# Inverse square roots of norms 1 and 2 as a power on GpSimd, and another order of work between norms 1 and 3

## Chip, cores and metric

One Trainium2 chip; the kernel runs on 8 cores, each with 4 of the 32 sequences. The time is device microseconds of the slowest core. Engines: PE is TensorE (its weight loads apart, as PEld), DVE is VectorE, ACT is ScalarE, POOL is GpSimd, SP issues the DMAs.

## What is computed

Four residual steps on x (32 sequences of 128 tokens, 128 wide), each behind a layer norm:

```python
x = x + _L0_xattn_ref(_layernorm(x), ctx, 32, ...)   # scores q.k, top 32 of 128, softmax, values
x = x + _L0_ffn_ref(_layernorm(x), Win, ...)         # per channel: 64 small MLPs of 16 hidden
x = x + _L1_xattn_ref(_layernorm(x), ctx, ...)       # own norm inside; 16 heads of 64
x = x + _L1_ffn_ref(_layernorm(x), Wg, ...)          # 8 experts, 2 chosen per token, hidden 512, Gelu

def _layernorm(x, axis=-1, eps=1e-05):
    return (x - mean) / jnp.sqrt(var + eps)
```

The texts number the norms by the kernel's n: n=0 before the first attention, n=1 before the small MLPs, n=2 before the second attention (two layer norms in a row, folded into one: scale 1 + eps, and eps squared), n=3 before the experts.

## The kernel before

Each core holds its 4 sequences as one tile x of 128 x 512 (tokens on partitions) and works on it in two halves, p = 0 and p = 1, of two sequences each. All engines have one program written out by hand in its order; they meet by semaphores only, and an engine that waits holds everything behind it in its own order.

A norm goes like this. DVE takes moments (`moments` L948, L950; `aggregate` L952, L955), which gives mean and variance in `mv`. For n = 0, 1 and 2, ACT takes the square root (`deviation` L744, L747, with `eps` as bias), DVE the reciprocal (L967), and DVE subtracts and scales (`apply` L961, L976, tile `xn`). For n = 3, POOL does the inverse root as a power instead (`invert` L286: L290 adds eps into `var`, L292 raises to -0.5 into `rstd`), and DVE waits for that. PE then transposes `xn` (`turn_x` L384, L389), and ACT copies the result from PSUM (`copy_x` L755, `copy_x_c` L845).

The square root needs another table in ACT than Exp, so ACT loads tables by dummy activations (`table` L740, L742): Sqrt at its start, Exp before the first softmax, Sqrt again behind `copy_fill(3)` (L822), Exp again behind `copy_fill(15)` (L860), and Gelu before the experts.

Fills. The keys and values of the second attention need only the context, so PE computes them in 16 pieces, `fill(f)` (L391; keys f = 0 to 7, L405, values f = 8 to 15, L408), put where it would wait otherwise. They use two PSUM banks in turn: fill f waits for ACT's copy of fill f-2 (`copy_fill` L750, L753). Before the change, `fill(10)` stands between the two transposes of norm 1, `fill(11)` between the hidden sums of the small MLPs (L493) and their output product (L500), and 12, 13, 14 ahead of norm 2's first transposes, `fill(15)` behind them.

Experts' weights. Each weight is split into two float16 parts. POOL scales it in place (L295, L298), rounds it (L313, L316) and subtracts (L319, L322): six steps an expert. For experts 1 and 3, ACT does the rounding (`upper_w1` L759, `upper_w2` L763), and POOL only scales and subtracts: four steps (L300, L302, L304). POOL's order before: expert 0, then the output bias of the small MLPs (`add_bias`, L347), experts 1, 2 and the scaling of 3, then the gate's product (L358), and, once norm 2 is applied (L360), the rest of 3 and all of 4. Experts 5, 6 and 7 come in single steps between the units (L363 to L378).

Units. The second attention runs in 16 half-steps u. PE makes scores (L551), DVE their maxima (L1104), ACT the exponentials (L873), DVE the reciprocal of the sums (L1112), POOL multiplies by it (L373), PE transposes (L562), DVE copies (L1119), PE multiplies by the values (L576). The projection (L593) and x's update (L1134) follow. POOL's `invert(0)` for norm 3 stands before u = 12, `invert(1)` behind all steps. Before the loop, PE forms the queries (L520, L530), which ACT and DVE copy (L865, L1123, L1127).

The experts then run on PE (L599 to L601 and L643 to L645), with Gelu and rounding on ACT (L922, L936) and the subtraction of the rounded hidden values on DVE (L1215).

Of the kernel before, what the change touches and what calls it, by code (L numbers as in the profile page):

```python
# [26 lines left out]
P = 128  # L27
# [51 lines left out]
def build(nc, t, out):  # L79
    with ExitStack() as ctx:  # L80
        def sb(name, shape, dt=F32):
            return ctx.enter_context(nc.sbuf_tensor(name, shape, dt))
# [28 lines left out]
        var = sb("var", [P, J])  # L111
        eps = sb("eps", [P, 2])
        scrap = sb("scrap", [P, 2])
# [117 lines left out]

        E_A, E_L = 1, 5
        NF = CH + 2 * J
# [39 lines left out]
        def _(pool):  # L273
            own = Own(pool, pool_own)
            own.did(pool.memset(power[:, :], -0.5))
            pool.memset(eps[:, 0:1], LN_EPS)
            pool.memset(eps[:, 1:2], LN_EPS * LN_EPS).then_inc(eps_ok, 1)
            pool.wait_ge(ld_wa, 16)
# [6 lines left out]

            def invert(p):  # L286

                s = slice(JP * p, JP * (p + 1))
                pool.wait_ge(var_d, p + 1)
                own.did(pool.tensor_scalar(var[:, s], mv[:, s, 1], 1.0, LN_EPS, ALU.mult, ALU.add))  # L290
                own.after()
                pool.tensor_tensor(rstd[:, s], var[:, s], power[:, :], ALU.pow).then_inc(rstd_d, 1)  # L292

            def scale_w1(e):
                return own.did(pool.tensor_scalar(w1raw[:, e, :], w1raw[:, e, :], float(W1SCALE), 0.0, ALU.mult, ALU.add))  # L295
# [3 lines left out]

            def lower(e, one, two):  # L300
                own.after(one)
                pool.tensor_tensor(w1lo[:, e, :], w1raw[:, e, :], w1hi[:, e, :], ALU.subtract)  # L302
                own.after(two)
                pool.tensor_tensor(w2lo[:, e, :], w2raw[:, e, :], w2hi[:, e, :], ALU.subtract).then_inc(e_split, 1)  # L304

            def split_steps(e):
                pool.wait_ge(ld_e[e], 32)
                one = scale_w1(e)
                yield
                two = scale_w2(e)  # L310
                yield
                own.after(one)
                three = own.did(pool.tensor_scalar(w1hi[:, e, :], w1raw[:, e, :], 1.0, 0.0, ALU.mult, ALU.add))  # L313
                yield
                own.after(two)
                four = own.did(pool.tensor_scalar(w2hi[:, e, :], w2raw[:, e, :], 1.0, 0.0, ALU.mult, ALU.add))  # L316
                yield
                own.after(three)
                pool.tensor_tensor(w1lo[:, e, :], w1raw[:, e, :], w1hi[:, e, :], ALU.subtract)  # L319
                yield  # L320
                own.after(four)
                pool.tensor_tensor(w2lo[:, e, :], w2raw[:, e, :], w2hi[:, e, :], ALU.subtract).then_inc(e_split, 1)  # L322
                yield
# [18 lines left out]
            own.after()  # L342
            add_bias(boA[:, :], J, bias_a)
            for e in range(E_A):
                split_expert(e)

            add_bias(blk(rows, R_BOUT), 2 * J, bias_b)  # L347
            pool.wait_ge(ld_e[1], 32)
            pool.wait_ge(e_hi, 2)
            one = scale_w1(1)  # L350
            lower(1, one, scale_w2(1))
            split_expert(2)
            pool.wait_ge(ld_e[3], 32)
            pool.wait_ge(e_hi, 4)
            one = scale_w1(3)
            two = scale_w2(3)
            pool.wait_ge(tg_ok, 1)
            gated = own.did(pool.tensor_scalar(boC[:, :], blk(rows, R_BC), tgate[:, 0:1], 0.0, ALU.mult, ALU.add))  # L358

            pool.wait_ge(xn_ok, 3 * J)  # L360
            lower(3, one, two)
            split_expert(4)
            last = split_last()  # L363
            for u in range(2 * UNITS):
                if u == 4:
                    own.after(gated)
                    add_bias(boC[:, :], 3 * J, bias_c)

                if u == 12:
                    invert(0)  # L370
                pool.wait_ge(c_rec, u + 1)
                pv = pr[:, u % 4, :].rearrange("p (a n) -> p a n", n=P)
                pool.tensor_tensor(pv, pv, prec[:, u % 4, :].unsqueeze(2).to_broadcast([P, 4, P]),  # L373
                                   ALU.mult).then_inc(c_norm, 1)
                if u != 11:
                    next(last, None)
            for _ in last:
                pass  # L378
            invert(1)


        @block.tensor
        def _(pe):
# [7 lines left out]
            def fill(f):  # L391

                b = bank(FILL[f % 2])
                if f == 0:
                    pe.wait_ge(ld_wk, 16)
                if f == CH:
                    pe.wait_ge(ld_wv, 16)
                if f >= 2:

                    pe.wait_ge(f_copy, f - 1)  # L400
                else:

                    pe.wait_ge(a_kc, 2)
                if f < CH:
                    pe.matmul(b, blk(wk, f), ctxT[:, :], start=True, stop=True).then_inc(f_mm, 1)  # L405
                else:
                    j, half = divmod(f - CH, 2)
                    pe.matmul(b, blk(ctxT, j), wv[:, N * half:N * (half + 1)], start=True, stop=True).then_inc(f_mm, 1)  # L408
# [71 lines left out]
            turn_x(1, 0, bank(TURN[0]))  # L480
            fill(10)
            turn_x(1, 1, bank(TURN[1]))
# [7 lines left out]
            for h in range(PE_H):  # L490
# [3 lines left out]
                          stop=(h == PE_H - 1)).then_inc(b_mac, 1)  # L494
            fill(11)

            pe.wait_ge(b_g, 1)
            for p in range(2):
# [3 lines left out]
                ins.then_inc(b_o, 1)  # L502
            fill(12)
            fill(13)
            fill(14)
            turn_x(2, 0, bank(TURN[0]))
# [232 lines left out]
        def _(act):  # L739
# [3 lines left out]

            def deviation(n, p, eps_col, scale=1.0):  # L744
                js = slice(JP * p, JP * (p + 1))
                act.wait_ge(var_ok, 2 * n + p + 1)
                act.activation(std[:, js], mv[:, js, 1], ACT.Sqrt, bias=eps[:, eps_col:eps_col + 1],  # L747
                               scale=scale).then_inc(std_ok, 1)

            def copy_fill(f):  # L750
                act.wait_ge(f_mm, f + 1)
                dst = kT[:, f, :] if f < CH else vC[:, f - CH, :]
                act.activation(dst, bank(FILL[f % 2]), ACT.Copy).then_inc(f_copy, 1)  # L753
# [14 lines left out]
            table(ACT.Sqrt)  # L768
            deviation(0, 0, 0)
            deviation(0, 1, 0)  # L770
            copy_x(0, 0)
# [49 lines left out]
            copy_fill(3)  # L821
            table(ACT.Sqrt)  # L822
            copy_fill(4)
            copy_pa(1)
            copy_fill(5)
            deviation(1, 0, 0)
            copy_fill(6)
            copy_fill(7)
            deviation(1, 1, 0)
            copy_fill(8)  # L830
            copy_fill(9)
            copy_x(1, 0)
            upper_w1(1)
            copy_fill(10)
            copy_x(1, 1)
# [13 lines left out]

            upper_w1(3)  # L850
            upper_w2(3)
            copy_fill(11)
            copy_fill(12)
            deviation(2, 0, 1, 1.0 + LN_EPS)
            copy_fill(13)
            copy_fill(14)
            copy_x_c(0)
            deviation(2, 1, 1, 1.0 + LN_EPS)
            copy_fill(15)
            table(ACT.Exp)  # L860

# [28 lines left out]
            for c in range(2, CH - 2):  # L890
                copy_q(c)
                if c == 3:
                    copy_x_c(1)
            exps(0)
            exps(1)
# [48 lines left out]
        def _(dve):  # L944
# [15 lines left out]

            def apply(p, n, invert=True):  # L961

                js = PAIRS[p]
                s = slice(js[0], js[-1] + 1)
                if invert:
                    dve.wait_ge(std_ok, 2 * n + p + 1)
                    own.did(dve.reciprocal(rstd[:, s], std[:, s]))  # L967
                    dve.wait_ge(var_ok, 2 * n + p + 1)
                if n >= 1:

                    dve.wait_ge(turned, J * (n - 1) + JP * (p + 1))
                own.after()
                if not invert:
                    dve.wait_ge(var_d, p + 1)
                for j in js:
                    dve.tensor_scalar(blk(xn, j), blk(x, j), mv[:, j, 0:1], rstd[:, j:j + 1], ALU.subtract,  # L976
                                      ALU.mult).then_inc(xn_ok, 1)
# [50 lines left out]
            def update_a(p):  # L1028
# [11 lines left out]
                moments(js)  # L1040
                aggregate(js, var_ok)

# [42 lines left out]
            def statistics(p):  # L1085
                dve.wait_ge(x_b, p + 1)
                moments(PAIRS[p])
                aggregate(PAIRS[p], var_ok)

# [48 lines left out]
            def norm_d(p):  # L1138

                aggregate(PAIRS[p], var_d)  # L1140
                yield
                dve.wait_ge(rstd_d, p + 1)
                apply(p, NORM_D, invert=False)

# [214 lines left out]
```

## Time and profile before

| | |
|---|---|
| time, median of 3 runs | 134.54 us (134.44 to 134.64) |
| the profiled execution | 134.51 us, its span 132.7 us |
| spans of the 8 cores | 132.1 to 132.7 us |
| granted clock of TensorE | 0.999 to 1.000 of full |
| PE busy | 124.2 us, 94% of the span |
| ACT busy | 103.5 us, 78% |
| DVE busy | 91.2 us, 69% |
| POOL busy | 59.7 us, 45% |

The slices give an engine's busy share in tenths, each slice a fortieth of the span (3.3 us). The chain of waits follows the work that ended last back to its releasers: start, length, engine, tile, line, and how many instructions. The timelines give start, length, engine, line, operation, tiles and shapes, the count, and in brackets the idle time of the engine just before, and what ended it. A busy PE is not PE at its peak, and POOL's spans are rough.

### The profile page before, as it was taken

To read this page: it belongs to the slowest core of one execution; us is meant where nothing else is said; L and a number is where in the kernel's file an instruction comes from. 1 tells how busy PE (TensorE), PEld (TensorE's weight loads), DVE (VectorE), ACT (ScalarE), POOL (GpSimd) and SP (SyncE) were. 2 spreads that over 40 slices of the span, in tenths; PEclk is the share of its full clock that TensorE was granted. 3 is DMA by queue.
4 is the path that set the end of the run, shared out by engine and by line. 5 is a ranking of instruction groups with operands and counts; after the bars stand their busy time and mean duration, and the time that the engine had idled before them with its cause. 6 is when DMAs were issued, how large, how long until landed. Compare 5 with 4: busy or idle time off the path is not lost.

```text
span 132.7 us, 3230 instructions; the slowest of 8 cores (132.1 to 132.7 us)
## 1 busy us (share of the span) xinstructions
PE 124.2 (94%) x1150; PEld 94.7 (71%) x1150; DVE 91.2 (69%) x285; ACT 103.5 (78%) x294; POOL 59.7 (45%) x77
## 2 busy tenths in 40 slices
PE   6998989979999999889999969999999999999992
PEld 2364534346436677768888848999899999989992
DVE  0729995669563698757768886487657896656783
ACT  4158996889489583977888984899979999988950
POOL 1051509679918996999797979101100000000000
PEclk9999999999999999999999999999999999999999
DMA  4870299999300000000000000000000000100001
GB/s 111 159 279 2 39 280 341 298 306 344 143 0 0 0 0 0 7 0 2 5 2 0 5 0 0 0 5 0 0 5 0 5 2 0 40 7 0 5 0 40
DMA packets 4352, 8.07 MB, mean 61 GB/s; under 512 B 616, under 2 KB 1392, under 8 KB 4336
## 3 DMA queue, kind: packets, MB, share of 16 engines
q1 hardware_dynamic: 4336, 7.86, 19.8%
q8 instruction: 9, 0.15, 0.5%
q14 instruction: 7, 0.06, 0.1%
HBM read 7.60 MB, written 0.26 MB: 59 GB/s over the span
## 4 chain that ended last, share of the span: by engine, by line
PE 70%; POOL 12%; DVE 6%; ACT 6%; issue 4%; DVEq 0%; POOLq 0%; ACTq 0%
POOL pr L373 7%; PE ps L643 6%; PE ps L645 5%; PE ps L644 5%; PE ps L599 5%; PE ps L600 5%; PE ps L601 5%; PE ps L413 4%; PE ps L408 4%; PE ps L593 4%; PE ps L493 4%; PE ps L576 3%; PE ps L562 3%; PE ps L520 3%; PE ps L551 3%
## 5 line engine op out<-in xcount | busy, mean ns | idle before, releaser
L873 ACT ACTIVATE pr<-ps,nmax 128x128 f32<-128x128 f32 x64 | 22.6, 373 | 6.1 <-DVE nmax L1104 6.1
L922 ACT ACTIVATE kT<-ps,cols_sb 128x256 f32<-128x256 f32 x44 | 17.2, 474 | 2.3 <-PE ps L601 2.0
L373 POOL TENSOR_TENSOR pr<-pr,prec 128x512 f32<-128x512 f32 x16 | 16.6, 1038 | 3.8 <-DVE prec L1112 3.7
L601 PE MATMUL ps<-xhi,w1lo 128*128 128x256 f16 x64 | 17.4, 273 | 0.0
L600 PE MATMUL ps<-xlo,w1hi 128*128 128x256 f16 x64 | 17.4, 272 | 0.0
L599 PE MATMUL ps<-xhi,w1hi 128*128 128x256 f16 x64 | 17.4, 272 | 0.0
L1215 DVE TENSOR_TENSOR kT<-kT 128x1024 f16<-128x1024 f32 x10 | 12.2, 1225 | 6.3 <-ACT kT L936 6.3
L643 PE MATMUL ps<-w2hi,kT 128*128 128x128 f16 x88 | 15.3, 219 | 0.1
L645 PE MATMUL ps<-w2hi,kT 128*128 128x128 f16 x88 | 15.3, 219 | 0.0
L644 PE MATMUL ps<-w2lo,kT 128*128 128x128 f16 x88 | 15.3, 219 | 0.0
L1104 DVE TENSOR_REDUCE nmax<-ps 128x4 f32<-128x512 f32 x16 | 10.8, 677 | 5.7 <-PE ps L551 5.7
L1119 DVE COPY pts<-ps 128x512 f32<-128x512 f32 x16 | 11.0, 685 | 4.6 <-PE ps L562 4.6
L873 ACT ACTIVATION_READ_ACCUMULATOR pr<-ps,nmax 128x1 f32 x64 | 13.6, 213 | 0.0
L936 ACT ACTIVATE kT<-kT 128x1024 f16<-128x1024 f32 x11 | 11.6, 1057 | 0.7
L562 PE MATMUL ps<-wa_sb,pr 128*128 128x128 f32 x64 | 10.2, 282 | 1.9 <-POOL pr L373 1.9
L562 PEld LDWEIGHTS ps<-wa_sb,pr 128*128 128x128 f32 x64 | 7.0, 141 | 4.3 <-POOL pr L373 3.6
L551 PE MATMUL ps<-kT,qT 64*128 64x128 f32 x128 | 9.3, 285 | 0.0
L551 PEld LDWEIGHTS ps<-kT,qT 64*128 64x128 f32 x128 | 7.8, 187 | 1.8 <-issue 1.5
L643 PEld LDWEIGHTS ps<-w2hi,kT 128*128 128x128 f16 x88 | 8.7, 99 | 0.5 <-issue 0.3
L1231 DVE SCALAR_TENSOR_TENSOR vA<-ps,gw,vA 128x128 f32<-128x128 f32 x28 | 8.5, 344 | 0.7 <-PE ps L645 0.7
L1215 DVE TENSOR_TENSOR vC<-vC 128x1024 f16<-128x1024 f32 x5 | 6.1, 1224 | 4.2 <-ACT vC L936 4.2
L405 PE MATMUL ps<-ctxT_sb,wk_sb 128*128 128x512 f32 x16 | 8.2, 606 | 0.7 <-ACT kT L753 0.7
(148 smaller groups left out, 326.4 us busy)
## 6 DMA issues: line engine op xcount, KB each, us to landing
w1raw<-w SPq DMA_DIRECT2D x8, 256.0 KB, 7.6
w2raw<-w SPq DMA_DIRECT2D x8, 256.0 KB, 8.1
wk_sb<-wk SPq DMA_DIRECT2D x1, 512.0 KB, 6.7
wv_sb<-wv SPq DMA_DIRECT2D x1, 512.0 KB, 5.4
wq_sb<-wq SPq DMA_DIRECT2D x1, 512.0 KB, 7.8
wo_sb<-wo SPq DMA_DIRECT2D x1, 512.0 KB, 11.0
wa_sb<-wa SPq DMA_DIRECT2D x2, 192.0 KB, 4.9
rows_sb<-rows SPq DMA_DIRECT2D x1, 320.0 KB, 7.0
```

The lines of the kernel that those rows point to most:

```text
L373: pool.tensor_tensor(pv, pv, prec[:, u % 4, :].unsqueeze(2).to_broadcast([P, 4, P]), ALU.mult).then_inc(c_norm, 1)
L551: ins = pe.matmul(blk(bank(2 * (n % 2) + e), a), qT[r, 4 * g + a, P * j:P * (j + 1)], kT[r, 4 * g + a, P * j:P * (j + 1)], start=True, sto ...
L562: ins = pe.transpose(blk(bank(PT[u % 2]), a), blk(pr[:, u % 4, :], a), ident)
L599: pe.matmul(dst, wh, ah, start=True, stop=False)
L600: pe.matmul(dst, wh, al, start=False, stop=False)
L601: return pe.matmul(dst, wl, ah, start=False, stop=True)
L643: pe.matmul(result(s, i), hh, w2hi[:, e, w], start=(c == 0), stop=False)
L644: pe.matmul(result(s, i), hh, w2lo[:, e, w], start=False, stop=False)
L645: ins = pe.matmul(result(s, i), hl, w2hi[:, e, w], start=False, stop=(c == HC - 1))
L873: ins = act.activation(blk(pr[:, u % 4, :], a), blk(bank(u % 4), a), ACT.Exp, scale=-1.0, bias=nmax[:, u % 4, a:a + 1], accum_out=psums[:, ...
L922: act.activation(hid[s % 3][:, c, :], bank(L1[c])[:, 0:HALF], ACT.Gelu, scale=1.0 / W1SCALE, bias=cols[:, C_MB1 + k:C_MB1 + k + 1]).then_i ...
L1215: dve.tensor_tensor(hlo[s % 3], hid[s % 3], hhi[s % 3], ALU.subtract).then_inc(d_hlo, 1)
```

## The change

Norms 1 and 2 get their inverse root from POOL as norm 3 does: `invert(n, p, scale, add)` runs on POOL behind the moments, DVE waits for it in `apply`, and ACT's `deviation` is left for norm 0 alone. ACT's second loads of Sqrt and Exp go.

The order of work changes with it. On POOL: norm 1's inverses stand first, then the small MLPs' bias, experts 0 and 1, norm 2's inverses, the gate's product, and behind norm 2 experts 2 and 3; experts 4 to 7 come between the units and behind them, norm 3's inverses staying where they were. ACT now rounds the weights of experts 1, 2 and 3: expert 2's between the copies of fills 10 to 12, expert 3's behind the copies of the queries, just before the first exponentials. On PE, `fill(10)` moves to where `fill(11)` was, and fills 11 to 14 stand together ahead of norm 2's first transposes. The values are filled by half first and then by sequence; all keys and values are as they were.

```diff
-        E_A, E_L = 1, 5
+        E_A, E_L = 2, 4
...
-            def invert(p):
+            def invert(n, p, scale=1.0, add=LN_EPS):
                 s = slice(JP * p, JP * (p + 1))
-                pool.wait_ge(var_d, p + 1)
-                own.did(pool.tensor_scalar(var[:, s], mv[:, s, 1], 1.0, LN_EPS, ALU.mult, ALU.add))
+                pool.wait_ge(var_d, 2 * (n - 1) + p + 1)
+                own.did(pool.tensor_scalar(var[:, s], mv[:, s, 1], scale, add, ALU.mult, ALU.add))
                 own.after()
                 pool.tensor_tensor(rstd[:, s], var[:, s], power[:, :], ALU.pow).then_inc(rstd_d, 1)
...
+            MADE = (1, 2, 3)
             def split_steps(e):
                 pool.wait_ge(ld_e[e], 32)
+                if e in MADE:
+                    pool.wait_ge(e_hi, 2 * MADE.index(e) + 2)
                 one = scale_w1(e)
                 yield
                 two = scale_w2(e)
                 yield
+                if e in MADE:
+                    own.after(one)
+                else:
...
                 pool.tensor_tensor(w1lo[:, e, :], w1raw[:, e, :], w1hi[:, e, :], ALU.subtract)
...
             add_bias(boA[:, :], J, bias_a)
+            invert(1, 0)
+            invert(1, 1)
+            add_bias(blk(rows, R_BOUT), 2 * J, bias_b)
             for e in range(E_A):
                 split_expert(e)
-            add_bias(blk(rows, R_BOUT), 2 * J, bias_b)
-            pool.wait_ge(ld_e[1], 32)
-            pool.wait_ge(e_hi, 2)
-            one = scale_w1(1)
-            lower(1, one, scale_w2(1))
-            split_expert(2)
-            pool.wait_ge(ld_e[3], 32)
-            pool.wait_ge(e_hi, 4)
-            one = scale_w1(3)
-            two = scale_w2(3)
+            invert(2, 0, 1.0 + LN_EPS, LN_EPS * LN_EPS)
+            invert(2, 1, 1.0 + LN_EPS, LN_EPS * LN_EPS)
             pool.wait_ge(tg_ok, 1)
             gated = own.did(pool.tensor_scalar(boC[:, :], blk(rows, R_BC), tgate[:, 0:1], 0.0, ALU.mult, ALU.add))
             pool.wait_ge(xn_ok, 3 * J)
-            lower(3, one, two)
-            split_expert(4)
+            for e in range(E_A, E_L):
+                split_expert(e)
             last = split_last()
...
                 if u == 12:
-                    invert(0)
+                    invert(NORM_D, 0)
...
             for _ in last:
                 pass
-            invert(1)
+            invert(NORM_D, 1)
...
-                    j, half = divmod(f - CH, 2)
+                    half, j = divmod(f - CH, J)
                     pe.matmul(b, blk(ctxT, j), wv[:, N * half:N * (half + 1)], start=True, stop=True).then_inc(f_mm, 1)
...
             turn_x(1, 0, bank(TURN[0]))
-            fill(10)
             turn_x(1, 1, bank(TURN[1]))
...
-            fill(11)
+            fill(10)
             pe.wait_ge(b_g, 1)
...
-            fill(12)
-            fill(13)
-            fill(14)
+            for f in range(11, 15):
+                fill(f)
             turn_x(2, 0, bank(TURN[0]))
             fill(15)
...
             copy_fill(3)
-            table(ACT.Sqrt)
             copy_fill(4)
             copy_pa(1)
-            copy_fill(5)
-            deviation(1, 0, 0)
-            copy_fill(6)
-            copy_fill(7)
-            deviation(1, 1, 0)
-            copy_fill(8)
-            copy_fill(9)
+            for f in range(5, 10):
+                copy_fill(f)
             copy_x(1, 0)
             upper_w1(1)
-            copy_fill(10)
             copy_x(1, 1)
             upper_w2(1)
...
-            upper_w1(3)
-            upper_w2(3)
+            copy_fill(10)
+            upper_w1(2)
             copy_fill(11)
+            upper_w2(2)
             copy_fill(12)
-            deviation(2, 0, 1, 1.0 + LN_EPS)
             copy_fill(13)
             copy_fill(14)
             copy_x_c(0)
-            deviation(2, 1, 1, 1.0 + LN_EPS)
             copy_fill(15)
-            table(ACT.Exp)
...
                 if c == 3:
                     copy_x_c(1)
+            upper_w1(3)
+            upper_w2(3)
             exps(0)
...
-            def apply(p, n, invert=True):
+            def apply(p, n):
...
+                if n == 0:
+                    dve.wait_ge(std_ok, p + 1)
                     own.did(dve.reciprocal(rstd[:, s], std[:, s]))
...
+                else:
+                    dve.wait_ge(rstd_d, 2 * (n - 1) + p + 1)
+                    dve.wait_ge(var_d, 2 * (n - 1) + p + 1)
+                    own.after()
                     dve.wait_ge(turned, J * (n - 1) + JP * (p + 1))
```

## Rows read from the trace of the kernel before

**Rows 1.** page, PE's busy tenths in 40 slices of 3.3 us

```profile
PE   6998989979999999889999969999999999999992
```

**Rows 2.** chain of waits, 18 to 28 us: start, length, what

```profile
18.02 1.28 ACT L742
...
20.06 0.22 PE ps L405
...
21.72 0.62 DVE x_res L1037 x2
...
22.89 0.25 DVE mv L955 x2
...
24.59 0.59 PE ps L389 x2
...
25.18 0.86 PE ps L408 x2
...
26.26 1.83 PE ps L486 x8
```

**Rows 3.** chain of waits, 35 to 59 us

```profile
35.05 2.87 PE ps L408 x6
...
58.38 1.01 POOL pr L373
```

**Rows 4.** timeline of PE and ACT, 17 to 20 us

```profile
17.31 1.88 PE L405 MATMUL ps<-ctxT_sb,wk_sb 128*128 128x512 f32 x4
...
19.43 0.58 ACT L753 ACTIVATE kT<-ps 128x512 f32<-128x512 f32 x1
```

**Rows 5.** timeline of DVE and POOL at norm 3, first half

```profile
71.58 0.25 DVE L955 BATCH_NORM_AGGREGATE mv<-stats 128x2 f32<-128x6 f32 x2
...
71.91 0.19 POOL L290 TENSOR_SCALAR var<-mv 128x2 f32<-128x2 f32 x1 [0.35 <-DVE mv L955]
...
72.19 0.71 POOL L292 TENSOR_TENSOR rstd<-var,power 128x2 f32<-128x2 f32 x1
```

**Rows 6.** timeline of POOL and DVE at norm 1

```profile
23.30 1.15 POOL L322 TENSOR_TENSOR w2lo<-w2raw,w2hi 128x512 f16<-128x512 f32 x1
...
23.32 1.47 DVE L976 TENSOR_SCALAR xn<-x_res,mv,rstd 128x128 f32<-128x128 f32 x2
...
25.00 0.60 DVE L976 TENSOR_SCALAR xn<-x_res,mv,rstd 128x128 f32<-128x128 f32 x2
```

**Rows 7.** timeline of ACT, 26 to 45 us

```profile
26.84 0.63 ACT L765 ACTIVATE w2hi<-w2raw 128x512 f16<-128x512 f32 x1
...
39.75 1.28 ACT L742 ACT_TABLE_LOAD   x1
...
42.47 0.83 ACT L865 ACTIVATE qT<-ps 128x256 f32<-128x256 f32 x2
...
44.72 0.37 ACT L873 ACTIVATE pr<-ps,nmax 128x128 f32<-128x128 f32 x1 [1.43 <-DVE nmax L1104]
```

**Rows 8.** timeline of POOL, 27 to 48 us

```profile
27.62 0.62 POOL L295 TENSOR_SCALAR w1raw<-w1raw 128x512 f32<-128x512 f32 x1 [0.67 <-ACT w2hi L765]
...
31.04 0.61 POOL L295 TENSOR_SCALAR w1raw<-w1raw 128x512 f32<-128x512 f32 x1
...
35.60 0.61 POOL L295 TENSOR_SCALAR w1raw<-w1raw 128x512 f32<-128x512 f32 x1
...
47.20 1.04 POOL L373 TENSOR_TENSOR pr<-pr,prec 128x512 f32<-128x512 f32 x1 [0.15 <-DVE prec L1112]
```

**Rows 9.** timeline of POOL, DVE and PE, 82 to 93 us

```profile
82.31 1.16 POOL L322 TENSOR_TENSOR w2lo<-w2raw,w2hi 128x512 f16<-128x512 f32 x1
...
92.39 0.19 POOL L290 TENSOR_SCALAR var<-mv 128x2 f32<-128x2 f32 x1 [8.92 <-DVE mv L955]
...
85.95 1.22 DVE L1215 TENSOR_TENSOR kT<-kT 128x1024 f16<-128x1024 f32 x1
...
88.83 0.22 PE L643 MATMUL ps<-w2hi,kT 128*128 128x128 f16 x1
```

More of the change, by code:

```diff
@@ L111, in build @@
         var = sb("var", [P, J])
-        eps = sb("eps", [P, 2])
+        eps = sb("eps", [P, 1])
         scrap = sb("scrap", [P, 2])
@@ L275, in _ @@
             own.did(pool.memset(power[:, :], -0.5))
-            pool.memset(eps[:, 0:1], LN_EPS)
-            pool.memset(eps[:, 1:2], LN_EPS * LN_EPS).then_inc(eps_ok, 1)
+            pool.memset(eps[:, 0:1], LN_EPS).then_inc(eps_ok, 1)
             pool.wait_ge(ld_wa, 16)
@@ L298, in scale_w2 @@
                 return own.did(pool.tensor_scalar(w2raw[:, e, :], w2raw[:, e, :], float(W2SCALE), 0.0, ALU.mult, ALU.add))
[L300 to L304, printed above, removed]
+            MADE = (1, 2, 3)
             def split_steps(e):
                 pool.wait_ge(ld_e[e], 32)
+                if e in MADE:
+                    pool.wait_ge(e_hi, 2 * MADE.index(e) + 2)
                 one = scale_w1(e)
@@ L311, in split_steps @@
                 yield
[L312 to L318, printed above, removed]
+                if e in MADE:
+                    own.after(one)
+                else:
+                    own.after(one)
+                    three = own.did(pool.tensor_scalar(w1hi[:, e, :], w1raw[:, e, :], 1.0, 0.0, ALU.mult, ALU.add))
+                    yield
+                    own.after(two)
+                    four = own.did(pool.tensor_scalar(w2hi[:, e, :], w2raw[:, e, :], 1.0, 0.0, ALU.mult, ALU.add))
+                    yield
+                    own.after(three)
                 pool.tensor_tensor(w1lo[:, e, :], w1raw[:, e, :], w1hi[:, e, :], ALU.subtract)
                 yield
-                own.after(four)
+                if e in MADE:
+                    own.after(two)
+                else:
+                    own.after(four)
                 pool.tensor_tensor(w2lo[:, e, :], w2raw[:, e, :], w2hi[:, e, :], ALU.subtract).then_inc(e_split, 1)
@@ L742, in table, with deviation @@
                 act.activation(scrap[:, 0:1], eps[:, 0:1], func)
-            def deviation(n, p, eps_col, scale=1.0):
+            def deviation(p):
                 js = slice(JP * p, JP * (p + 1))
-                act.wait_ge(var_ok, 2 * n + p + 1)
-                act.activation(std[:, js], mv[:, js, 1], ACT.Sqrt, bias=eps[:, eps_col:eps_col + 1],
-                               scale=scale).then_inc(std_ok, 1)
+                act.wait_ge(var_ok, p + 1)
+                act.activation(std[:, js], mv[:, js, 1], ACT.Sqrt, bias=eps[:, 0:1]).then_inc(std_ok, 1)
             def copy_fill(f):
                 act.wait_ge(f_mm, f + 1)
-                dst = kT[:, f, :] if f < CH else vC[:, f - CH, :]
+                if f < CH:
+                    dst = kT[:, f, :]
+                else:
+                    half, j = divmod(f - CH, J)
+                    dst = vC[:, 2 * j + half, :]
                 act.activation(dst, bank(FILL[f % 2]), ACT.Copy).then_inc(f_copy, 1)
@@ L768, in _ @@
             table(ACT.Sqrt)
-            deviation(0, 0, 0)
-            deviation(0, 1, 0)
+            deviation(0)
+            deviation(1)
             copy_x(0, 0)
@@ L959, in aggregate @@
                         ins.then_inc(mark, 1)
-            def apply(p, n, invert=True):
+            def apply(p, n):
                 js = PAIRS[p]
                 s = slice(js[0], js[-1] + 1)
-                if invert:
-                    dve.wait_ge(std_ok, 2 * n + p + 1)
+                if n == 0:
+                    dve.wait_ge(std_ok, p + 1)
                     own.did(dve.reciprocal(rstd[:, s], std[:, s]))
-                    dve.wait_ge(var_ok, 2 * n + p + 1)
-                if n >= 1:
+                    dve.wait_ge(var_ok, p + 1)
+                    own.after()
+                else:
+                    dve.wait_ge(rstd_d, 2 * (n - 1) + p + 1)
+                    dve.wait_ge(var_d, 2 * (n - 1) + p + 1)
+                    own.after()
                     dve.wait_ge(turned, J * (n - 1) + JP * (p + 1))
-                own.after()
-                if not invert:
-                    dve.wait_ge(var_d, p + 1)
                 for j in js:
@@ L1040, in update_a @@
                 moments(js)
-                aggregate(js, var_ok)
+                aggregate(js, var_d)
             choose(0)
@@ L1087, in statistics @@
                 moments(PAIRS[p])
-                aggregate(PAIRS[p], var_ok)
+                aggregate(PAIRS[p], var_d)
             update_b(0)
@@ L1141, in norm_d @@
                 yield
-                dve.wait_ge(rstd_d, p + 1)
-                apply(p, NORM_D, invert=False)
+                apply(p, NORM_D)
             def go_on(steps, n=1):
```

## The prediction

> **What bounds the kernel now.** I read the slices first, then the chain of waits, then the timelines of the engines that the chain names. PE is busy in almost every slice of 3.3 us, and from 79 us on in all but the last [rows 1]. So time can be won only where PE still waits. In the stretch that the change edits, the chain shows two such places. The first is norm 1 (n counts from 0), 18 to 26 us: a table load, the update of x, the moments and the transposes stand in the chain one behind the other [rows 2]. The second is the start of the unit loop: from 47.20 to 59.39 us the chain runs mostly through POOL [rows 3, 8]. What norm 1 gains is therefore worth only as much as POOL's first unit moves. The profiled execution took 134.51 us beside a median of 134.54; its span is 132.7, so 1.8 us lie around it. The sum is made against 134.51.
>
> **The change, part by part.**
>
> Sqrt load gone. The load ran from 18.02 for 1.28 us, with a dummy of 0.20 behind it, and ACT's copy of fill 4 stood until 19.43 [rows 2, 4], though fill 4 is the first half of four passes that began at 17.31 [rows 4]. PE's fill 6 needs that copy and began at 20.06 [rows 2]. Without the load, it can begin when PE is through its passes (17.31 plus four of 0.43, half of the fill's 0.86) and two transposes of together 0.22 (25.18 + 0.86 = 26.04 to 26.26) [rows 2, 4]: 19.25. The attention product and the update of x follow. **Gain 0.82.** The moments end at 22.32 instead of 23.14 (22.89 + 0.25) [rows 2].
>
> Inverse on POOL. Before, the second pair was normalised from 25.00, 1.86 after its moments [rows 2, 6]. Norm 3 shows the new way: moments end at 71.83, the power at 72.90 [rows 5]; with 0.08 for waking DVE (71.83 to 71.91) 1.15. So 0.71 less, if nothing disturbs it. But DVE now normalises the first pair just when POOL inverts the second. What such a meeting costs shows here: the pair took 1.47 beside POOL's subtraction from 23.30, and 0.60 with POOL idle [rows 6]. Whether a power of 0.71 on two columns waits for DVE, no row shows. Bounds: nothing (a gain is out, since the power can't start ahead of its moments), or a wait for both of DVE's instructions, about 0.45 by estimate (POOL would wake at 22.40, and the pair would end at 22.85). I take 0.15, nearer to nothing, because the power is the second of POOL's two and the first falls before or between DVE's two. **Gain 0.56**, sum 1.38. The Trainium skill, "SBUF — State Buffer", section "Who interferes with whom", says that DVE and GpSimd share one pair of ports, and the first to issue holds it for its whole instruction. The first pair at 23.32 agrees; by that rule alone the power comes 0.45 late and the time is 134.8, and by no meeting at all it is 134.3.
>
> Fill 10 out of the transposes' gap. Before, PE began the product behind the transposes (L486) 0.66 after the last normalised block (25.60 to 26.26); transposes end only 0.39 after their last block (24.79 to 25.18) where nothing else is between [rows 2, 6]. **Gain 0.27**, sum 1.65. Fill 10 is paid later: it takes the old place of fill 11, and four fills instead of three stand between the output product and norm 2's transposes. Three took 2.87 [rows 3], so one costs 0.96; bounds 0.86 [rows 2] and 1.1 (an estimate for ACT's two roundings of expert 2, now between the copies that free the banks). **Loss 0.94**, sum 0.71.
>
> Norm 2 on POOL costs nothing: update to moments 1.42 (21.72 to 23.14), inverse 1.15 and pair 0.60 make 3.2 us, and the cover is the four fills, 3.8 us. POOL is free for it: bias B, expert 0 (six steps, 4.56: 31.04 to 35.60) and expert 1 (four steps, 3.42: 27.62 to 31.04) [rows 8] end about a microsecond before norm 2's moments. If that cover failed, each 0.1 of it would come into the sum. The second pair has a margin of some 0.6 as well, of which the gate's product on POOL (it follows the power at once) may take 0.3.
>
> Exp load gone (39.75, 1.28) [rows 7]: it ended at 41.03, and the first query copies stood behind it. How long their products had been ready no row singles out; bounds 0 and 0.2, the dummy's length. **Gain 0.12**, the upper half, since PE had no fill left to do by then; sum 0.83. The order of the values' fills moves no wait. SP's queue and its DMAs stay as they are.
>
> New wait on POOL. Expert 3 is now split by POOL before the first unit, but ACT rounds its two weights only after its last query copy, which ended at 43.30 before (42.47 + 0.83) [rows 7]. ACT itself has room: it idled 1.43 before the first exponentials [rows 7], and two roundings of 0.63, overlapping the copy and each other, take 1.1 to 1.26. POOL however stands at that semaphore, and its whole queue behind: 43.30 + 1.10, 0.15 to wake it (26.84 + 0.63 to 27.62), 3.42 for the four steps, makes 47.97 [rows 7, 8], less the 0.83 gained: 47.14. Before, unit 0 began at 47.20, 0.15 after POOL was free [rows 8]. **So of 0.83 only about 0.06 to 0.1 is left**; POOL would give back all of a gain under 0.77.
>
> Units: the same kinds of steps fall between the same units, so the loop only shifts. Six steps of expert 7 come behind it, where POOL idled 8.92 us [rows 9]: 4.56 us, ending at 88.0, and norm 3's second inverse comes at 92.39. That I cost at nothing, with the rival below.
>
> Sum: 134.51 - 0.1 = **134.4 us**. What is late next is POOL's expert 3, waiting for ACT.
>
> **The rivals.**
>
> Slower: DVE behind POOL at the start of the experts. DVE's first subtraction of hidden values ran 85.95 to 87.17, and PE needs it at 88.83 [rows 9], 1.66 later. POOL was idle then and now subtracts until 88.0. If DVE's subtraction is held as its normalising was [rows 6], it starts at 88.0 and ends at 89.27, and PE stands for 0.44, in a stretch where it never catches up [rows 1]: 134.86. It decides from the point where POOL holds DVE past 87.6. For it speaks that POOL's subtractions are those of 23.30; against it, that no subtraction of DVE with two operands in SBUF meets a busy POOL in this trace. By the section of the Trainium skill named above, two SBUF operands are enough to meet a GpSimd instruction that reads SBUF; that rule gives this rival's time, and no row here shows it. Chance 0.25.
>
> Faster: the front moves further. With no meeting at norm 1 (0.15), fills at 0.86 (0.08) and roundings that overlap as I assumed, the gain in front is 1.06, POOL's first unit begins at 46.91 and the time is 134.2; a few more tenths from ACT's freed queue would make it 134.0. For it: POOL ran 0.19 and 0.71 undisturbed at norm 3 [rows 5]. Against it: POOL's wait is tied to the query copies, which need the whole PE chain. Chance 0.22.
>
> Loads that come back: should Relu need a table that Exp's load doesn't bring, ACT loads twice more, 1.28 each, once on the path to the hinges and once ahead of the exponentials: up to 135.5. Copies ran after the load at 39.75 without another [rows 7], which speaks against it; Relu ran under Sqrt's load alone. Chance 0.05.
>
> **How the numbers follow.** The forecast, a shift within 0.3 of 134.4 either way, has 0.45 (its own range 134.1 to 134.7); 0.03 is left for what I haven't seen. No change within 0.2% (0.27 us) is about what a measurement of this kernel can tell. Faster: most of the faster rival (0.20) and the lower edge of the forecast (0.12), 0.32. Slower: the larger part of the slower rival (0.18), the returned loads (0.05) and the upper edge with the rest (0.05), 0.28. The remainder, 0.40, is no change. The range reaches from a front that gains 1.4 (133.8) to the slower rival with POOL's power at its upper bound (135.1).
>
> **What would show it.** Right: no table load between the first Exp load and Gelu's; fill 6 near 19.25; the last block of norm 1 near 24.2; norm 2's first transposes some 0.7 earlier than 37.92 (35.05 + 2.87); POOL idle for about a microsecond before expert 3's first scaling, released by ACT; unit 0 within 0.3 of 47.1. The forecast falls if unit 0 starts with no wait for ACT before it, or if the expert stretch is longer than before: then PE waits for DVE's first subtraction, which would start after 87.5. The power is mis-sized if it takes much over 0.71 while DVE normalises.

## Result, and the profile after

The changed kernel took **135.72 us** (median of 4 runs, 135.53 to 135.89) beside 134.57 for the kernel before on the same chip (4 runs): ratio 1.0071, interval 1.004 to 1.0102. It is slower by about 1.0 us by the ratio (the medians lie 1.15 apart), outside the range of the prediction. Its profiled execution took 135.65 us with a span of 133.8, the spans of the cores 132.6 to 133.8; before, they lay 0.6 apart, now 1.2. In the runs of e1 to e4 below, cores 0 to 3 (and core 7 in e3) show a granted clock of TensorE of 0.95 to 0.99 where the others have 1.00, the kernel before beside them too, so of these runs only the cores at 1.00 are read, and no times are compared.

Page of the changed kernel, busy times and PE's slices:

```profile
PE 123.7 (92%) x1150; PEld 94.6 (71%) x1150; DVE 92.1 (69%) x281; ACT 101.1 (76%) x288; POOL 62.0 (46%) x82
...
PE   6978999879999989889999969999999999999992
```

ACT lost 2.4 us, the two loads among it, POOL gained 2.3, and PE does about the same work in a longer span. The slices look like [rows 1]: stalls of half a microsecond don't show in slices of 3.3. So the chain comes next.

Chain of waits of the changed kernel on its slowest core (5), 15 to 59 us; start, length, what:

```profile
15.91 6.26 DMA wv_sb<-wv
...
22.21 2.00 PE ps L406 x4
24.23 0.46 ACT vC L752
...
24.72 0.39 ACT x L756
...
25.15 1.88 PE ps L483 x8
...
34.00 3.89 PE ps L406 x8
...
43.15 0.52 ACT w1hi L760
43.66 0.53 ACT w2hi L764
...
44.34 0.62 POOL w1raw L294
...
47.78 1.00 POOL pr L371
```

Three things in it answer to [rows 2, 3]. Where the table load, DVE's moments and the transposes stood, there is now a DMA: the weights `wv` of the values, which fill 8 needs. Ahead of norm 2 four fills stand for three, 3.89 for 2.87 us. And ahead of unit 0, POOL waits for ACT's two roundings of expert 3.

Timelines of the changed kernel on core 5, norm 1 to the first unit (start, length, engine, line, operation, tiles, in brackets the idle time before):

```profile
19.57 1.02 PE L403 MATMUL ps<-ctxT_sb,wk_sb 128*128 128x512 f32 x2
...
22.21 1.98 PE L406 MATMUL ps<-wv_sb,ctxT_sb 128*128 128x512 f32 x4 [0.31 <-DMA wv_sb<-wv]
...
22.29 0.25 DVE L947 BATCH_NORM_AGGREGATE mv<-stats 128x2 f32<-128x6 f32 x2
22.68 0.60 DVE L969 TENSOR_SCALAR xn<-x_res,mv,rstd 128x128 f32<-128x128 f32 x2
23.63 0.60 DVE L969 TENSOR_SCALAR xn<-x_res,mv,rstd 128x128 f32<-128x128 f32 x2 [0.35 <-POOL rstd L291]
...
22.63 0.19 POOL L289 TENSOR_SCALAR var<-mv 128x2 f32<-128x2 f32 x1 [0.95 <-DVE mv L947]
22.90 0.69 POOL L291 TENSOR_TENSOR rstd<-var,power 128x2 f32<-128x2 f32 x1
...
44.34 0.62 POOL L294 TENSOR_SCALAR w1raw<-w1raw 128x512 f32<-128x512 f32 x1 [1.39 <-ACT w2hi L764]
...
47.73 1.04 POOL L371 TENSOR_TENSOR pr<-pr,prec 128x512 f32<-128x512 f32 x1
```

Norm 1 itself does what was forecast: the second pair is normalised 1.09 behind its moments (22.54 to 23.63), where [rows 2, 6] had 1.86. But the last block is ready at 24.23 and PE begins the product behind it only at 25.15, 0.92 later, because fill 8 stood for `wv`, and ACT must copy the late fills before it copies x.

Timelines of the changed kernel on core 5 at the start of the experts, which answer to [rows 9]:

```profile
86.27 1.16 POOL L320 TENSOR_TENSOR w1lo<-w1raw,w1hi 128x512 f16<-128x512 f32 x1
87.39 1.16 POOL L326 TENSOR_TENSOR w2lo<-w2raw,w2hi 128x512 f16<-128x512 f32 x1
...
86.37 2.21 DVE L1256 TENSOR_TENSOR gm<-cols_sb,gif 128x16 f32<-128x16 f32 x2
88.50 1.22 DVE L1207 TENSOR_TENSOR kT<-kT 128x1024 f16<-128x1024 f32 x1
...
89.82 0.22 PE L639 MATMUL ps<-w2hi,kT 128*128 128x128 f16 x1 [0.32 <-issue]
```

Two tiny products of the gate's mask, 128 x 16, take 2.21 us, and 2.21 or 2.22 on every other core: they end when POOL's two subtractions of expert 7 end, and the subtraction of hidden values behind them on DVE starts at 88.50. PE stops for it ahead of its first product with the second weights, and this shows only as "issue" 0.32.

To set the executions side by side I took four moments on each core from the timelines, counted from the core's first key product of the first attention (which leaves out how late a core starts): PE's product behind norm 1 (L483 after, L486 before), the first product with the queries' weights, POOL's first unit, and PE's first product with the experts' second weights. Means of 8 cores, us:

| | before | after |
|---|---|---|
| first key product to product behind norm 1 | 18.95 | 17.90 |
| first key product to first query product | 31.89 | 31.75 |
| first key product to unit 0 | 40.03 | 40.48 |
| unit 0 to first second-layer product | 41.6 (every core) | 42.1 (every core) |

So the front gained 1.05 to the hidden products and 0.14 to the queries, lost 0.45 by unit 0, and the expert stretch lost another 0.46 to 0.5. On the slowest cores (4 before, 5 after) unit 0 comes 0.53 later (47.20 to 47.73; 0.32 of it that core 5 started later) and the experts' second layer 0.99 later (88.83 to 89.82). The spans differ by 1.1.

### The profile page after: what moved, and what is told of

It reads as the page before. It is cut to its first block, busy times and chain, and to the rows that moved or that the text cites. A ratio compares the mean times of both kernels' runs of the same rounds, so it can differ in the third digit from the quotient of the medians.

```text
span 133.8 us, 3229 instructions; the slowest of 8 cores (132.6 to 133.8 us)
## 1 busy us (share of the span) xinstructions
PE 123.7 (92%) x1150; PEld 94.6 (71%) x1150; DVE 92.1 (69%) x281; ACT 101.1 (76%) x288; POOL 62.0 (46%) x82
## 4 chain that ended last, share of the span: by engine, by line
PE 62%; POOL 14%; DMA 9%; ACT 6%; issue 3%; DVE 3%; SPq 1%; DVEq 0%; POOLq 0%; ACTq 0%
POOL pr L371 7%; PE ps L639 6%; PE ps L640 5%; PE ps L641 5%; PE ps L595 5%; PE ps L597 5%; PE ps L596 5%; PE ps L406 5%; DMA wv_sb<-wv 5%; DMA ctxT_sb<-ctxT 4%; PE ps L589 4%; PE ps L490 4%; PE ps L572 3%; PE ps L558 3%; PE ps L516 3%
## 5 line engine op out<-in xcount | busy, mean ns | idle before, releaser
L914 ACT ACTIVATE kT<-ps,cols_sb 128x256 f32<-128x256 f32 x44 | 17.3, 476 | 2.6 <-PE ps L597 2.3
L326 POOL TENSOR_TENSOR w2lo<-w2raw,w2hi 128x512 f16<-128x512 f32 x8 | 9.3, 1157 | 0.0
L320 POOL TENSOR_TENSOR w1lo<-w1raw,w1hi 128x512 f16<-128x512 f32 x8 | 9.3, 1156 | 0.0
```

The costliest lines, as they stand in the source:

```text
L914: act.activation(hid[s % 3][:, c, :], bank(L1[c])[:, 0:HALF], ACT.Gelu, scale=1.0 / W1SCALE, bias=cols[:, C_MB1 + k:C_MB1 + k + 1]).then_i ...
```

## Experiments

The theory after the result: three losses, each by itself. **A**, POOL's expert 7 holds DVE at the start of the experts, 0.46. **B**, `wv` now lands after it is wanted, up to 0.6. **C**, POOL waits for ACT's roundings of expert 3, some 0.7. Rivals: the stall comes from the units' order and not from POOL; `wv` is hidden; the power or fill 10's new place costs the time.

**e1: expert 7 split behind norm 3's inverses** (change of the kernel after).

```diff
-                for e in range(E_L, E):
+                for e in range(E_L, E - 1):
...
             invert(NORM_D, 1)
+            split_expert(E - 1)
```

> The changed kernel, with POOL's six steps of expert 7 moved behind norm 3's second inverse. Theory A (DVE's small products and first subtraction at the start of the experts stand behind POOL's expert 7, so that PE waits for them): the time from POOL's unit 0 to PE's first second-layer product falls from about 42.1 us to the 41.6 of before, the pair of L1256 from 2.21 us to about 0.26, and the time from 135.7 to about 135.25. Theory B (all of the loss lies ahead of the units): no change, 135.7.

Unit 0 to the second layer took 41.6 on all of cores 4 to 7, as in the kernel before (core 5: 46.91 to 88.51). DVE's timeline of this kernel, core 5:

```profile
85.45 0.26 DVE L1257 TENSOR_TENSOR gm<-cols_sb,gif 128x16 f32<-128x16 f32 x2
85.63 1.22 DVE L1208 TENSOR_TENSOR kT<-kT 128x1024 f16<-128x1024 f32 x1
```

The pair is back at 0.26 us from 2.21. A holds: what stalls PE is the six steps' place.

**e2 and e6: the kernel before, with six steps of POOL that nobody needs at the same place.** The steps have expert 7's shapes and write into tiles that are free by then. In e2 each waits for the one before it, which leaves gaps of about 0.1 us; in e6 they follow each other as an expert's steps do (shown; in e2 a wait stands behind every step):

```diff
             for _ in last:
                 pass
...
+            marks = [own.did(pool.tensor_scalar(raw, raw, 1.0, 0.0, ALU.mult, ALU.add)) for raw in raws]
...
+            for i, raw in enumerate(raws):
+                own.after(marks[i])
+                his.append(own.did(pool.tensor_scalar(spare16[:, i, :], raw, 1.0, 0.0, ALU.mult, ALU.add)))
+            for i, raw in enumerate(raws):
+                own.after(his[i])
+                own.did(pool.tensor_tensor(low16[:, i, :], raw, spare16[:, i, :], ALU.subtract))
             invert(1)
```

> The kernel before, with six more POOL instructions of the shapes of an expert's six steps, on data that nobody reads, behind its last step and ahead of norm 3's second inverse. Theory A: that alone makes PE wait some 0.45 us for DVE's first subtraction, 134.6 becomes 135.0. Theory B: POOL's work there costs nothing, 134.6.

> The kernel before with the same six extra POOL instructions as in the earlier run, but each waiting only for the one before its neighbour, as an expert's own steps do, so that they follow each other without a gap. Theory A (whoever issues first holds the other; a gap of 0.1 us let DVE's first subtraction in): now the pair of small products is held for about 2.2 us, unit 0 to the first second-layer product is 42.0 to 42.1 instead of 41.6, time 135.0 beside 134.6. Theory B (POOL's work there doesn't matter): 41.6 and 134.6.

e2 showed no stall: 41.63 from unit 0 to the second layer on cores 4 to 7. Its timelines of DVE and POOL, core 5, say why:

```profile
85.26 1.23 DVE L1277 TENSOR_TENSOR gm<-cols_sb,gif 128x16 f32<-128x16 f32 x2
86.42 1.21 DVE L1228 TENSOR_TENSOR kT<-kT 128x1024 f16<-128x1024 f32 x1
...
85.29 1.17 POOL L390 TENSOR_TENSOR maskedA<-w1raw,maskedA 128x512 f16<-128x512 f32 x1
86.54 2.11 POOL L390 TENSOR_TENSOR maskedA<-w2raw,maskedA 128x512 f16<-128x512 f32 x1
```

The pair waited for one subtraction only (1.23). In POOL's gap DVE got its long subtraction off at 86.42, and now POOL's step, issued 0.12 later, was the one held: 2.11 us for 1.17. Without the gaps, e6, timelines of core 7:

```profile
85.96 2.21 DVE L1275 TENSOR_TENSOR gm<-cols_sb,gif 128x16 f32<-128x16 f32 x2
88.09 1.21 DVE L1226 TENSOR_TENSOR kT<-kT 128x1024 f16<-128x1024 f32 x1
...
86.98 1.16 POOL L389 TENSOR_TENSOR sA<-w2raw,maskedA 128x512 f16<-128x512 f32 x1
...
89.41 0.22 PE L654 MATMUL ps<-w2hi,kT 128*128 128x128 f16 x1 [0.32 <-issue]
```

The same 2.21, the same late subtraction, the same 0.32 at PE, and 42.1 us on every core. The time was 135.06 (12 runs) beside 134.74: ratio 1.0026, interval 1.0003 to 1.005. So POOL's work alone, with no part of the change, makes the stall of A; its price in time is 0.3, with an interval that holds the 0.46 of the traces.

**e3: `wv` loaded ahead of expert 0** (change of the kernel after).

```diff
-            load_expert(0)
             sp.dma_start(wv[:, :], t["wv"]).then_inc(ld_wv, 16)
+            load_expert(0)
```

> The changed kernel, with wv's load issued ahead of expert 0's. Theory C (the front gained 0.5 us less than worked out because fill 8 now comes up before wv has landed): fill 8 no longer waits for a DMA, PE's hinge product comes 0.3 to 0.5 earlier against its first keys, unit 0 too, 135.7 becomes 135.3. Rival (the late cores were late from their start, or another load is late instead): fill 8 waits as long, or the gain is lost again before unit 0; 135.6 to 135.7.

Fill 8 no longer waits for a DMA. PE's timeline, core 5:

```profile
21.14 1.98 PE L406 MATMUL ps<-wv_sb,ctxT_sb 128*128 128x512 f32 x4
```

On cores 4 to 6 the product behind norm 1 comes 17.2 to 17.3 after the first keys, against 17.9 in the kernel after, and 0.42 behind the last normalised block (23.66 to 24.08 on core 5) against 0.92. B holds for the front.

**e4: ACT rounds expert 3 early, ahead of and between its copies of fills 10 to 12** (change of the kernel after).

```diff
-            copy_fill(10)
             upper_w1(2)
-            copy_fill(11)
             upper_w2(2)
+            upper_w1(3)
+            copy_fill(10)
+            copy_fill(11)
+            upper_w2(3)
             copy_fill(12)
...
-            upper_w1(3)
-            upper_w2(3)
             exps(0)
```

> The changed kernel, with ACT's roundings of experts 2 and 3 moved ahead: three behind the hidden activations where ACT idles 1.65 us, the fourth between the copies of fills 11 and 12. Theory D (POOL's wait for expert 3's rounding sets unit 0): the wait of 1.39 us goes, unit 0 starts when its reciprocal is there, 0.6 to 0.7 earlier, 135.7 becomes 135.05. Rival (the roundings hold the copies that free the fills' banks, or PE's order sets unit 0): 135.3 to 135.7.

The output product of the small MLPs to unit 0 took 13.77, against 14.46: 0.69 less. POOL's timeline, core 5: it is done early, and unit 0 waits for DVE's reciprocal, as before the change.

```profile
43.89 1.15 POOL L326 TENSOR_TENSOR w2lo<-w2raw,w2hi 128x512 f16<-128x512 f32 x1
45.74 1.04 POOL L371 TENSOR_TENSOR pr<-pr,prec 128x512 f32<-128x512 f32 x1 [0.69 <-DVE prec L1105]
```

**e5: e1, e3 and e4 together.**

> The changed kernel with all three: expert 7 behind norm 3's second inverse, wv's load first, the roundings ahead. If the three causes add (0.46 at the start of the experts, about 0.6 at fill 8, 0.69 at unit 0): unit 0 some 0.8 earlier than in the kernel before against the first keys, unit 0 to the first second-layer product 41.6 us, 133.8 beside 134.6 of before. Rival (they hide one another: the earlier front is lost again ahead of unit 0): 134.3 to 134.6.

133.94 us (12 runs) beside 134.74 for the kernel before: ratio 0.994, interval 0.9919 to 0.9962. With the three losses taken away, the change is **faster than the kernel before**, and some 1.8 us faster than as it was made (135.72, on another chip).

**e11: the same without `wv` first** (e1 and e4 alone).

> As the run with all three, but wv's load behind expert 0's as in the changed kernel. Theory C (wv's landing costs the late front about 0.6 us): fill 8 waits for its DMA on most cores, time 134.4 to 134.5, spread of the cores wider than with all three. Rival (wv's order is worth nothing in the end): 133.9.

134.99 (12 runs; 134.67 before on that chip, ratio 1.0013, interval 0.9986 to 1.0039). `wv`'s place is worth 1.05 us against e5 (two chips; 1.0 by the ratios to their kernels before), not the half microsecond expected. On 5 of 8 cores fill 8 waits, for 0.48 to 1.51. Chain and PE's timeline of the slowest core, 3 (core 4 waits longest):

```profile
15.82 7.37 DMA wv_sb<-wv
...
23.23 1.98 PE L407 MATMUL ps<-wv_sb,ctxT_sb 128*128 128x512 f32 x4 [1.42 <-DMA wv_sb<-wv]
```

Core 3's span is 133.6, that of core 6, which doesn't wait, 131.3. The kernel's time is that of the slowest core, so a load that lands late on some cores costs its worst case and not its mean.

**e10: the kernel before with `wv` first** (the edit of e3).

> The kernel before with wv's load ahead of expert 0's, nothing else. Theory C (there the Sqrt load holds the front longer than wv does): no change within 0.2 per cent. Rival (the gain of the run with all three is wv's alone): 0.4 to 0.6 us faster.

135.21 (12 runs), ratio 1.004, interval 1.0019 to 1.0062: slower, which neither theory said. Expert 0 lands later, so POOL splits it later, beside both of DVE's pairs. Timelines of DVE and POOL, core 5:

```profile
23.40 0.94 DVE L976 TENSOR_SCALAR xn<-x_res,mv,rstd 128x128 f32<-128x128 f32 x2
...
24.54 2.03 DVE L976 TENSOR_SCALAR xn<-x_res,mv,rstd 128x128 f32<-128x128 f32 x2
...
24.22 1.15 POOL L319 TENSOR_TENSOR w1lo<-w1raw,w1hi 128x512 f16<-128x512 f32 x1
25.34 1.15 POOL L322 TENSOR_TENSOR w2lo<-w2raw,w2hi 128x512 f16<-128x512 f32 x1
```

The second pair takes 2.03 where it took 0.60 in [rows 6]. So in the kernel before, moving `wv` up costs more than it gives, and it gives little there, since fill 8 waited for it on two cores only. It pays in the new order, where POOL's expert work is out of norm 1.

**e9: e5 with the old roots of norms 1 and 2**: ACT's Sqrt and DVE's reciprocal, both table loads back, all in the new order of work.

```diff
-            invert(1, 0)
-            invert(1, 1)
...
-            invert(2, 0, 1.0 + LN_EPS, LN_EPS * LN_EPS)
-            invert(2, 1, 1.0 + LN_EPS, LN_EPS * LN_EPS)
...
             copy_fill(3)
+            table(ACT.Sqrt)
             copy_fill(4)
...
+            deviation(1, 0, 0)
...
+            deviation(2, 1, 1, 1.0 + LN_EPS)
             copy_fill(15)
+            table(ACT.Exp)
```

> As the run with all three (133.9), but norms 1 and 2 again by ACT's square root and DVE's reciprocal, with both loads, in the new order of work. Theory F (the Sqrt load is worth its 0.8 us, but the power itself next to nothing: what the old inverse cost beyond it was DVE held by POOL's subtraction, which the new order has moved away): the second pair of norm 1 starts 1.0 to 1.2 us after its moments, as with the power, PE's hinge product comes 0.8 later, the Exp load costs 0.1; time 134.8. Rival (the power is worth the 0.56 to 0.71 of the sum): 1.86 us from the moments to the second pair, hinge product 1.4 later, 135.4.

134.87 (12 runs; ratio 1.0025, interval 0.9999 to 1.0051). The loads and the roots together are worth 0.93 (134.87 less 133.94, two chips whose kernels before differ by 0.07; 1.1 by the ratios to them). DVE's timeline, core 0:

```profile
23.02 0.25 DVE L955 BATCH_NORM_AGGREGATE mv<-stats 128x2 f32<-128x6 f32 x2
...
24.26 0.60 DVE L976 TENSOR_SCALAR xn<-x_res,mv,rstd 128x128 f32<-128x128 f32 x2
```

From the end of the moments (23.27) to the second pair it is 0.99 by Sqrt and reciprocal, 0.99 to 1.00 on the other cores, against 1.09 or 1.10 by the power on every core of the kernel after and of e5. **The inverse on POOL in itself gains nothing at norm 1.** What the change gains there beside the order of work is the load. The 1.86 of the kernel before was POOL's subtraction in DVE's way [rows 6], and what removed it was that the expert's split left this place.

**e7 and e8: fill 10 back between norm 1's transposes**, in the kernel after (e7) and in e5 (e8).

```diff
             turn_x(1, 0, bank(TURN[0]))
+            fill(10)
             turn_x(1, 1, bank(TURN[1]))
...
-            fill(10)
+            fill(11)
...
-            for f in range(11, 15):
+            for f in range(12, 15):
                 fill(f)
```

> The changed kernel with fill 10 put back between norm 1's two transposes, its copy behind expert 1's first rounding as before, fill 11 ahead of the output product and three fills ahead of norm 2's transposes. Theory E (moving the fill out gains less in front, about 0.3 to 0.5, than the 0.97 it costs behind): hinge product 0.3 to 0.5 later, PE's first product with wq 0.4 to 0.6 earlier, time 135.7 becomes 135.2. Rival (the fill delays norm 1's second half by its whole 0.86, as POOL's inverse left no gap there): same or 0.1 either way, 135.7.

> As the run with all three, and fill 10 back between norm 1's transposes as well. Theory E: unit 0 a further 0.5 to 0.65 earlier, time 133.2 to 133.3, faster than both kernels. Rival (by then POOL's experts 2 and 3, not PE, set unit 0, or the copies of the fills do): 133.6 to 133.8.

e7 took 136.22 (6 runs; ratio 1.0115, interval 1.0077 to 1.0153), e8 133.94 (8 runs; 0.9922, 0.9883 to 0.996). Neither gained what was expected. From the first keys, the first query product comes earlier, by 0.4 in e7 (31.37 for 31.75) and 0.5 in e8 (30.67 for 31.20), but unit 0 comes 0.33 later behind it (e7 9.05 for 8.72; e8 8.36 for 8.03). Chain of waits, then timelines of PE and DVE, of e7, core 2:

```profile
37.05 0.54 PE ps L387 x2
...
39.84 0.22 PE ps L387 x2
...
39.14 0.70 PE L517 MATMUL ps<-x,wq_sb 128*128 128x256 f32 x2 [0.19 <-ACT vC L753]
39.67 0.38 PE L387 MATMUL ps<-wa_sb,xn 128*128 128x128 f32 x2
...
36.60 0.60 DVE L970 TENSOR_SCALAR xn<-x_res,mv,rstd 128x128 f32<-128x128 f32 x2 [0.80 <-POOL rstd L291]
...
38.98 0.65 DVE L970 TENSOR_SCALAR xn<-x_res,mv,rstd 128x128 f32<-128x128 f32 x2 [1.10 <-POOL rstd L291]
```

Norm 2's inverse had the four fills for cover, and three are too short. Its first transposes take 0.54 where the second take 0.22, as their second block is ready only at 37.20. The second query product waits for ACT's copy of fill 15. The second transposes start 0.04 behind the pair that they need (39.63 to 39.67), where the kernel after has 0.72 between (38.79 to 39.51, its core 2). What each of the last two costs was not tried apart.

So with norm 2's power on POOL, fill 10's place gives 0.2 at unit 0 at the most, and nothing that the times show. That e7 came out 0.5 above the kernel after is not explained by its profiled execution, which took 135.19: the two ran on different chips, and fill 8 waited for `wv` on 6 of 8 cores here as there. In the other five runs of e7 the slowest core's span is 134.2 to 135.0, beside 133.4 in the profiled one, which a late `wv` on one core could do; no trace of them was kept, so this stays open.

## Why the prediction was wrong

**What failed.**

- "Six steps of expert 7 come behind it ... That I cost at nothing." They cost 0.46 to 0.5 (e1, e6). This was the slower rival, with its place, its mechanism and 0.44, to which I gave 0.25. The case against it was that the trace showed no meeting of this sort; that was missing evidence, not evidence of no cost. The rule of the Trainium skill, "SBUF — State Buffer", section "Who interferes with whom" (a DVE instruction with two SBUF operands contends with a GpSimd one that reads SBUF; whoever issues first holds the ports), is borne out: DVE held in after and e6, POOL held in e2. The detail differed from the rival's: DVE's little gate products met POOL first, and the subtraction queued behind them.
- "SP's queue and its DMAs stay as they are." They did, and that is why it went wrong. I moved the front up by 1.65 and never set the landing of the weights against the earlier use, though fill 8 already stood in this stretch. The front gained 1.05 to the hidden products, 0.60 short of that; with `wv` out of the way it gained 1.65 to 1.75 (e3). In time it can cost more, 1.05 between e11 and e5, because the slowest core pays and fill 8 waited up to 1.51 there.

Nothing of this hides under POOL's wait for ACT: unit 0 follows the first query product by 8.71 to 8.73 on every core of the changed kernel, whether fill 8 waits there or not. The three losses add up. From the changed kernel to e5, unit 0 comes 1.25 earlier in the mean of the cores (40.48 to 39.23) and the stretch behind it is 0.49 shorter, 1.74 together; the time fell by 1.78.

Two things that the sum missed stood in the trace of the kernel before, on cores that the prediction's rows don't show (they are core 4's). Timelines of PE, POOL and DVE of the kernel before, core 3:

```profile
22.52 1.98 PE L408 MATMUL ps<-wv_sb,ctxT_sb 128*128 128x512 f32 x4 [0.80 <-DMA wv_sb<-wv]
...
21.38 1.15 POOL L322 TENSOR_TENSOR w2lo<-w2raw,w2hi 128x512 f16<-128x512 f32 x1
...
22.12 0.25 DVE L955 BATCH_NORM_AGGREGATE mv<-stats 128x2 f32<-128x6 f32 x2
...
22.55 0.60 DVE L976 TENSOR_SCALAR xn<-x_res,mv,rstd 128x128 f32<-128x128 f32 x2
...
23.36 0.60 DVE L976 TENSOR_SCALAR xn<-x_res,mv,rstd 128x128 f32<-128x128 f32 x2
```

Fill 8 waits for `wv` there already, 0.80 (and 0.21 on core 1). And POOL is through with its subtraction (22.53) before the first pair, so the old root takes 0.99 from the end of the moments (22.37) to the second pair (1.00 on core 1, 1.18 to 1.86 on the six others).

**What held.** Sqrt's load: fill 6 came 12.17 after the first keys (19.57 on core 5) for 12.98 before (20.06 on core 4), 0.81 for the forecast 0.82. Fill 10 out of the gap: 0.42 behind the last block where nothing else is late (e3), forecast 0.39. The payment for it: four fills 3.89 for three 2.87, 1.02 for 0.94. POOL's wait for ACT: it idles 1.39 for the roundings, and e4 gives 0.69 for the forecast give-back of 0.77. Norm 2 covered by the fills: yes, and with little to spare, as e7 and e8 show. No table load came back. With the two failed steps and POOL's wait taken away (e5), the sum of the front comes out: 0.69 ahead of the kernel before at the first query product (31.89 to 31.20) for the forecast 0.71, and 0.80 at unit 0 (40.03 to 39.23) for 0.83.

**Near in size, wrong in cause.** "Inverse on POOL, gain 0.56." The interval fell by 0.77 (1.86 on core 4 to 1.09; in the mean of the cores from 1.44), but e9 has 0.99 with the old root, as core 3 had before the change. The gain came from the move of POOL's expert work, which I had not costed at all; I even had the 1.47 beside it in view [rows 6]. **Mis-sized:** the meeting of power and pair, put at 0.15, cost nothing: the power took 0.69 (0.71 undisturbed [rows 5]) with the pair beside it at 0.60. By the rule of the Trainium skill as the prediction took it from that section (the first to issue holds the ports for its whole instruction) it would have been 0.45 late; the measurement decides.

Forecast and result thus differ by two terms, a front gain cut by a landing (0.60) and a stall put at zero (0.48). Together they make about what lies between the forecast, 0.1 faster, and the 1.0 slower that was measured. The wait on POOL had been seen, and it left nothing to pay them with.

## What to carry to other kernels

When a stretch is moved up, list every load that is used in it and set its landing on the slowest core against the new time of use; the kernel pays the worst core. Idle time on GpSimd is not free room: before work goes there, look at what DVE does in it with two SBUF operands, and who waits for that. When a path gets shorter, put the old instruction back in the new order once (as e9): it tells whether the new instruction or the new order won the time.

## What the runs showed of the hardware

- Who waits is a matter of a tenth of a microsecond. With POOL's subtractions back to back, DVE got in one instruction per subtraction (two products of 128 x 16: 2.21 us for 0.26); with a gap of 0.1 us it was ahead, and POOL's 1.17 became 2.11.
- A power on 128 x 2 took 0.69 to 0.71 on POOL and neither held nor was held by DVE's normalising pair, while a subtraction of 128 x 512 on POOL stretches the same pair from 0.60 to 1.47 and 2.03.
- The landing of the same `wv` load varies between cores and executions: behind expert 0's weights 5.4 to 7.7 us from its issue on the cores of the kernel before, 5.5 to 6.6 in the kernel after, 7.82 on core 4 of e4; ahead of them 3.8 to 5.4 (e5). The runs don't show why the cores differ.
